# Loads of x ahead of the attributes, and half of the gates computed in the first stage

## The diff under test

In the turns of the first stage the x rows are loaded ahead of the attribute pieces of the same turn. The half of the gates that needs h alone, with its biases, is computed there in two more pieces a turn (`gates0`), copied out by ScalarE and stored to HBM, 768 numbers a node; the store of the turned h falls away. The node update loads these rows instead of the turned h; VectorE adds them to the other half. ScalarE waits for the blank records before its first block, as its gate rows lie where those did.

```diff
         qrows = dram("dst_rows", (NPAD, HID))
         kvrows = dram("kv_rows", (LIVE * P, 2 * HID))
         h0d = dram("h0", (NPAD, HID))
-        h0Td = dram("h0T", (NPAD, HID))
+        h0gd = dram("h0_gates", (NPAD, 3 * HID))
         x1d = dram("x1", (NPAD, HID))
         based = dram("base", (NPAD, HID))
         hTd = dram("hiddenT", (NPAD, HID))
...
         acc1u = at(work, 0, NWIN * HEADS, WIN)
 
 
-        ghT = [at(node, 256 * s, 2, P) for s in range(2)]
-        ghTf = [node[:, 256 * s:256 * s + 256] for s in range(2)]
+        hgate = [ring[:, 3 * HID * s:3 * HID * (s + 1)] for s in range(2)]
+        gate_rows = ring[0:2, 2640:2640 + 3 * HID]
+        ghg = [ring[:, 256 + 3 * HID * s:256 + 3 * HID * (s + 1)] for s in range(2)]
         gh = [node[:, 512 + 256 * s:768 + 256 * s] for s in range(2)]
         gx = [node[:, 1024 + 256 * s:1280 + 256 * s] for s in range(2)]
         aggT = [at(node, 1536 + 256 * s, 2, P) for s in range(2)]
...
                     sp.dma_start(recc[z][:, :, R_ATTR:R_ATTR + ATTR], a["attr"].rearrange("(p c) f -> p c f", p=P)[
                         :, bass.ds(m * CH + s * SCOLS, CH), :]).then_inc(pr_attr[z], 16)
             load_attr(0)
+            sp.dma_start(gate_rows, a["b_gate"]).then_inc(pr["weights"], 16)
             after(pr["x_read"], BLOCKS)
             sp.dma_start(big[R_ATTR:R_ATTR + ATTR, :, :], a["w1_attr"].unsqueeze(1).broadcast_to([ATTR, NWIN0, HID])
                          ).then_inc(pr["weights"], 16)
             load_x_again(0)
             with sp.Fori(1, HALF) as m:
+                load_x_again(m)
                 load_attr(m)
-                load_x_again(m)
             for m in range(HALF, TURNS):
                 load_attr(m)
-            after(pr["weights"], 144)
+            after(pr["weights"], 160)
             barrier(sp, B_PREP)
 
 
...
             barrier(sp, B_E0)
 
 
-            for v, w in ((brz, a["b_ih"][0:512]), (brzh, a["b_hh"][0:512]), (bxn, a["b_ih"][512:768]),
-                         (bhn, a["b_hh"][512:768])):
-                sp.dma_start(v, row_of(w)).then_inc(node_loads, 16)
+            sp.dma_start(bxn, row_of(a["b_in3"])).then_inc(node_loads, 16)
 
             def load_gate(i):
                 for s in range(2):
                     b = i * 2 + s
-                    need_sp(n1["gate_psum"], i, i * 2, s - 1)
-                    sp.dma_start(ghTf[s], rows(h0Td, b)).then_inc(n1_hT[s], 16)
+                    need_sp(n1["n_pre"], i, i * 2, s - 1)
+                    sp.dma_start(ghg[s], rows(h0gd, b)).then_inc(n1_hT[s], 16)
                     need_sp(n1["x1"], i, i * 2, s - 1)
                     for v, t in ((gh[s], h0d), (gx[s], a["x"])):
                         sp.dma_start(v, rows(t, b)).then_inc(n1_in[s], 16)
             pairs(sp, load_gate)
-            after(node_loads, 64)
+            after(node_loads, 16)
             barrier(sp, B_N1)
 
 
...
                     act_.wait_ge(n0["h"], i * 2 + (s + 1))
                     act_.dma_start(rows(h0d, b), hb[s]).then_inc(n0_h[s], 16)
                     act_.wait_ge(n0["hT_psum"], i * 2 + (s + 1))
-                    need(act_, n0["pq_psum"], i, i * 2, s - 1)
-                    need(act_, n0_hT[s], i, 0, i * 16)
+                    need(act_, n0["gate_psum"], i, i * 2, s - 1)
                     hold(act_)
                     sc_.activation(hTf[s], banks[s][:, 0:256], ACT.Copy).then_inc(n0["hT"], 1)
-                    act_.wait_ge(n0["hT"], i * 2 + (s + 1))
-                    act_.dma_start(rows(h0Td, b), hTf[s]).then_inc(n0_hT[s], 16)
 
                     act_.wait_ge(n0["pq_psum"], i * 2 + (s + 1))
                     need(act_, n0_q[s], i, 0, i * 16)
...
                     sc_.activation(qst[s], banks[2 + s][:, 256:512], ACT.Copy).then_inc(n0["pq"], 1)
                     act_.wait_ge(n0["pq"], (i * 2 + (s + 1)) * 5)
                     act_.dma_start(rows(qrows, b), qst[s]).then_inc(n0_q[s], 16)
+                    act_.wait_ge(n0["gate_psum"], i * 2 + (s + 1))
+                    need(act_, n0_hT[s], i, 0, i * 16)
+                    hold(act_)
+                    sc_.activation(hgate[s][:, 0:512], banks[2 + s][:, :], ACT.Copy)
+                    sc_.activation(hgate[s][:, 512:768], banks[s][:, 256:512], ACT.Copy).then_inc(n0["gates"], 1)
+                    act_.wait_ge(n0["gates"], i * 2 + (s + 1))
+                    act_.dma_start(rows(h0gd, b), hgate[s]).then_inc(n0_hT[s], 16)
+            act_.wait_ge(pr["blank"], 16 * ITERS)
             pairs(act_, nodes0)
             for s in range(2):
                 for q in (n0_h, n0_hT, n0_q):
...
             barrier(v, B_E0)
 
 
-            v.wait_ge(node_loads, 64)
-            v.tensor_tensor(brz, brz, brzh, ALU.add).then_inc(n1["vstep"], 1)
-            v.wait_ge(n1["vstep"], 1)
+            v.wait_ge(node_loads, 16)
 
             def update0(i):
                 for s in range(2):
                     b = i * 2 + s
-                    st = Steps(v, n1["vstep"], b, 7, 1)
+                    st = Steps(v, n1["vstep"], b, 6)
                     v.wait_ge(n1["gate_psum"], b + 1)
+                    v.wait_ge(n1_hT[s], i * 16 + 16)
                     hold(v)
-                    v.tensor_tensor(rz[s], banks[2 + s][:, :], brz, ALU.add).then_inc(n1["rz_pre"], 1)
-                    st(v.tensor_tensor(gt, banks[4 + s][:, 256:512], bhn, ALU.add))
+                    v.tensor_tensor(rz[s], banks[2 + s][:, :], ghg[s][:, 0:512], ALU.add).then_inc(n1["rz_pre"], 1)
                     v.wait_ge(n1["rz"], b + 1)
-                    st(v.tensor_tensor(gt, gt, rz[s][:, 0:256], ALU.mult))
+                    hold(v)
+                    st(v.tensor_tensor(gt, ghg[s][:, 512:768], rz[s][:, 0:256], ALU.mult))
                     st(v.tensor_tensor(gt, gt, banks[4 + s][:, 0:256], ALU.add))
                     v.tensor_tensor(cand[s], gt, bxn, ALU.add).then_inc(n1["n_pre"], 1)
                     v.wait_ge(n1["n"], b + 1)
...
                     st(v.bn_stats(stats1[0][:, bass.ds(b, 1), :].rearrange("p a c -> p (a c)"), newx[s]))
                     st.end()
             pairs(v, update0)
-            stats_v(Steps(v, n1["vstep"], 0, 0, 1 + 7 * BLOCKS), stats1, pr["var"], pr["root"], 2)
+            stats_v(Steps(v, n1["vstep"], 0, 0, 6 * BLOCKS), stats1, pr["var"], pr["root"], 2)
             barrier(v, B_N1)
 
 
...
                 for s in range(STREAMS):
                     passed(CH - 1, s).then_inc(pr["hot_free"], 1)
             ranks(0)
-            pe.wait_ge(pr["weights"], 144)
+            pe.wait_ge(pr["weights"], 160)
 
             def turned0(i, s):
                 pe.wait_ge(n0["h"], i * 2 + (s + 1))
...
             def rows0(i, s):
                 pe.wait_ge(n0["hT"], i * 2 + (s + 1))
                 if not isinstance(i, int):
-                    pe.wait_ge(n0["pq"], (i * 2 + (s - 1)) * 5)
+                    pe.wait_ge(n0["gates"], i * 2 + (s - 1))
                 hold(pe)
                 mm(banks[2 + s][:, :], hT[s][:, 0, :], wpq[:, 0, :], start=True, stop=False)
                 mm(banks[2 + s][:, :], hT[s][:, 1, :], wpq[:, 1, :], start=False, stop=False)
                 mm(banks[2 + s][:, :], ones[0:1, :], b1row, start=False, stop=True).then_inc(n0["pq_psum"], 1)
 
+            def gates0(i, s):
+                pe.wait_ge(n0["pq"], (i * 2 + (s + 1)) * 5)
+                hold(pe)
+                for out_, cs in ((banks[2 + s][:, :], slice(0, 512)), (banks[s][:, 256:512], slice(512, 768))):
+                    for k in range(2):
+                        mm(out_, hT[s][:, k, :], wgate[:, 2 + k, cs], start=k == 0, stop=False)
+                    t = mm(out_, ones[0:2, :], gate_rows[:, cs], start=False, stop=True)
+                t.then_inc(n0["gate_psum"], 1)
+
             def node_piece(i, at_):
-                if at_ in (0, 3):
-                    turned0(i, at_ // 3)
-                elif at_ in (2, 5):
-                    rows0(i, at_ // 3)
+                if at_ < 6:
+                    (turned0, rows0, gates0)[at_ % 3](i, at_ // 3)
             assert TURNS == HALF + 1
             ranks(1, lambda m, at_: node_piece(0, at_))
             with pe.Fori(2, TURNS) as m:
...
             def gates(b):
                 s = b % 2
                 pe.wait_ge(n1["aggT"], b + 1)
-                pe.wait_ge(n1_hT[s], (b // 2) * 16 + 16)
                 if b > 1:
                     pe.wait_ge(n1["n_pre"], b - 1)
-                for j, (src, w) in enumerate(((aggT[s], 0), (aggT[s], 1), (ghT[s], 2), (ghT[s], 3))):
-                    mm(banks[2 + s][:, :], src[:, j % 2, :], wgate[:, w, 0:512], start=j == 0, stop=False)
+                for j in range(2):
+                    mm(banks[2 + s][:, :], aggT[s][:, j, :], wgate[:, j, 0:512], start=j == 0, stop=False)
                 mm(banks[2 + s][:, :], cts[s][0:1, :], fb[:, 0:512], start=False, stop=True)
-                for part in range(2):
-                    src = (aggT, ghT)[part][s]
```

(26 more changed lines are left out.)

## What the kernel has to compute

```python
h = relu(layernorm(x))
msg = relu(concat(h[src], h[dst], edge_attr) @ W1.T + b1) @ W2.T + b2
agg = segment_sum(msg, src)
gx = agg @ W_ih.T + b_ih
gh = h @ W_hh.T + b_hh              # needs h alone, not agg
r = sigmoid(gx[r] + gh[r]); z = sigmoid(gx[z] + gh[z])
n = tanh(gx[n] + r * gh[n])
x = x + (1 - z) * n + z * h
# then: layernorm, relu, and three attention layers over the same edges
```

## Baseline

| what | value |
|---|---|
| median of three runs | 4887.58 us |
| the profiled execution: its own time, and its span | 4895.03 us, 4893.3 us |
| PE busy | 3761.1 us (77%) |
| DVE busy | 3283.5 us (67%) |
| POOL busy | 2985.3 us (61%) |
| ACT busy | 1240.5 us (25%) |
| mean granted TensorE clock | 0.892 |

### One profiled run, no edit

One profiled execution on the slowest core, in us unless ns is written; L12 is line 12 of the kernel. 1 busy time (PEld: TensorE's weight loads), 2 busy tenths in 40 slices (PEclk: granted clock), 3 DMA queues, 4 the chain that ended last, 5 costly groups with the idle time before them and its releaser, 6 DMA issues.

```text
span 4893.3 us, 140096 instructions
## 1 busy us (share of the span) xinstructions
PE 3761.1 (77%) x36172; PEld 2922.4 (60%) x36173; DVE 3283.5 (67%) x9313; ACT 1240.5 (25%) x2644; POOL 2985.3 (61%) x3108
## 2 busy tenths in 40 slices
PE   5233323777777897788888888888888989998988
PEld 3111111555555444677777756777777567777776
DVE  9454443566666553488888845888888358888874
ACT  0011100444444212222222222222222222222223
POOL 3455556777777313677777714777776157777751
PEclk7566666788878898999999999999999999999999
DMA  9422222788884213566665034666651356666412
GB/s 373 106 77 76 75 77 69 136 147 140 141 142 87 56 61 103 160 166 177 169 170 149 11 102 137 169 177 167 169 132 27 94 142 172 175 171 170 112 32 68
DMA packets 625196, 621.89 MB, mean 127 GB/s; under 512 B 430254, under 2 KB 490078, under 8 KB 620352
## 3 DMA queue, kind: packets, MB, share of 16 engines
q0 software_dynamic: 196448, 443.25, 33.8%
q1 hardware_dynamic: 417408, 167.04, 14.6%
q10 hardware_dynamic: 11232, 10.23, 0.6%
HBM read 671.77 MB, written 123.01 MB: 162 GB/s over the span
## 4 chain that ended last, share of the span: by engine, by line
PE 49%; issue 15%; POOL 9%; DMA 9%; DVE 9%; ACT 7%; DVEq 1%; ACTq 1%; POOLq 0%; SPq 0%
PE bank L1774 15%; PE bank L1788 7%; ACT side L980 5%; POOL edge_records L699 5%; PE bank L1770 5%; DMA ring<-dst_rows,work 4%; PE bank L1756 4%; POOL ring L721 4%; PE bank L1693 3%; PE bank L1824 3%; DVE work L1337 3%; PE bank L1703 2%; DMA work<-in_x 1%; PE bank L1669 1%; DVE work L1077 1%
## 5 line engine op out<-in xcount | busy, mean ns | idle before, releaser
L784 POOL DMA_INDIRECT ring<-kv_rows,work x1776 | 1772.2, 998 | 589.4 <-issue 450.6
L1774 PE MATMUL bank<-big,side 128*128 x7104 | 1058.9, 282 | 0.0
L1774 PEld LDWEIGHTS bank<-big,side 128*128 128x128 f32 x7104 | 936.3, 192 | 49.8 <-issue 0.2
L721 POOL DMA_INDIRECT ring<-dst_rows,work x592 | 590.7, 998 | 190.0 <-issue 162.3
L1770 PE MATMUL bank<-neg,work 128*128 128x256 bf16 x1776 | 484.3, 273 | 219.7 <-ACT side L980 216.7
L1337 DVE TENSOR_REDUCE work<-bank 128x32 f32<-128x512 f32 x888 | 574.1, 682 | 52.4 <-PE bank L1774 51.0
L1390 DVE TENSOR_TENSOR work<-bank,work 128x1024 f32<-128x1024 f32 x444 | 543.6, 1224 | 15.4
L1756 PE MATMUL bank<-ident,ring 128*128 128x128 f32 x3552 | 510.6, 282 | 47.9 <-DMA ring<-kv_rows,work 34.4
L1361 DVE TENSOR_TENSOR work<-work,bank 128x64 f32 x1776 | 392.9, 221 | 230.2 <-DVE work L1361 102.5
L969 ACT ACTIVATE work<-work 128x64 f32<-128x64 f32 x444 | 113.9, 256 | 1673.0 <-DVE work L1348 1665.5
L1788 PE MATMUL bank<-work,ring 128*64 128x64 f32 x14208 | 513.6, 225 | 22.1 <-DVE work L1361 12.3
(11 more groups left out here) (244 smaller groups left out, 4621.5 us busy)
## 6 DMA issues: line engine op xcount, KB each, us to landing
edge_records<-ring POOLq DMA_DIRECT2D x37, 1024.0 KB, 41.5
work<-edge_records SPq DMA_DIRECT2D x148, 256.0 KB
ring<-kv_rows,work POOLq DMA_INDIRECT x1776
kv_rows<-side SPq DMA_DIRECT2D x75, 256.0 KB, 2.0
work<-edge_packs SPq DMA_DIRECT2D x444, 40.0 KB
hiddenT<-ring POOLq DMA_DIRECT2D x75, 128.0 KB, 2.0
ring<-dst_rows,work POOLq DMA_INDIRECT x592
big<-big SPq DMA_DIRECT2D x36, 256.0 KB, 3.2
```

The lines of the kernel that those rows point to most:

```text
L721: pool.indirect_dma_start(qg[t], None, qrows, bass.IndirectOffsetOnAxis(ap=rec[g][:, k, R_DST:R_DST + 1].bitcast(I32), axis=0), bounds_che ...
L784: pool.indirect_dma_start(kv[t], None, kvrows, bass.IndirectOffsetOnAxis(ap=index[g][:, k:k + 1].bitcast(I32), axis=0), bounds_check=live_ ...
L1774: m = mm(banks[2 + z][:, cs + 8 * WIN * j:cs + 8 * WIN * (j + 1)], kT[k][:, P * j:P * (j + 1)], q, start=False, stop=j == 1)
```

## Expected

Loops of waits, not one busy engine, were taken to set the pace in both stages. About 90 us saved in the first stage and 35 in the update left about 4763 us; forecast 4765, range 4715 to 4820.

## Timing with the edit

Run time went down by 1.7%.

The changed kernel takes 4802.78 us (median of 4 runs, 4800.9 to 4820.2) against 4887.76 us of the kernel before on the same chip; the ratio is 0.9834, with a 95% interval of 0.9811 to 0.9857. 4765 us were forecast, in a range of 4715 to 4820.

The account below looks back on a forecast made before the run.

Parts of the forecast that it names:

- The turn of the first stage: First stage: VectorE's loop about 42 us a turn, above GpSimd's 38; 7 to 8 us saved in 12 turns, about 90 us.
- The update: Node update: the loop through x1's and counts' stores loses 1.85 and 1.06 us a pair, about 35 us over 13 pairs.
- The rival: First stage: gates0 at half clock and ScalarE's copies add 22 us a turn against 18 removed; near 4900 us; slower 0.05.

## Afterwards

### Why the prediction was right, and where it was wrong

**The main cause.** The kernel got faster because x no longer waits behind an attribute load. That edit alone, without moving any gates, took 4734.0 us against 4889.4 before on that chip, more than the whole gain of 85 us; the first stage shrank from 861.1 to 708.4 us, and ScalarE's wait for x in its turns from 332.6 to 1.1 us. Moving the gates gave part of it back: with both, the first stage is 761.3 us long and the kernel takes 4802.8 us. The gates moved without the reorder took 5022.8 us, slower than before.

The time came out 38 us above the 4765 that were forecast, inside the range. That it did is in part luck: the forecast had two terms, some 90 us in the first stage and 35 in the update. The first gave 99.8 us and the second nothing.

**The turn of the first stage: right.** It was forecast at 42 us, from VectorE's loop of 31 and 5.5 us for each of two sets of gate products between rank steps, and GpSimd's 38 as the limit without them. The trace has 40.9 us a turn with waits of 5.5 us, 37.0 us with the reorder alone, where GpSimd no longer waits for VectorE, and 50.0 before.

**The update: wrong.** The step that failed said of the update's loop, from the store of x1 over that of the counts to the gate products and VectorE, that it "holds one set of gates a pair, which loses 1.85 and 1.06 us", 35 us in 13 pairs. The update went from 251.7 to 253.1 us. Two things stood in the place of that gain.

First, there is a second loop of nearly the same length that does not hold TensorE, and it was left when the products went. ScalarE works in order, and the sigmoid of a block stands behind the copy of the next block's counts, which waits for a store that GpSimd issues behind the x1 of the block before. With two products more in each block, whose results nobody reads, TensorE did not stand in the chain and that loop took 8.4 us a block. With the counts stored first, the changed kernel's update fell to 191.0 us and the kernel took 4745.2 us, against 4895.7 of the kernel before beside it. The chain of waits of before showed both the store of the counts and the gate products, as the two limits lay within some 0.3 us a block; the forecast read them as one loop. The same edit in the kernel before took its update from 251.7 to 233.7 us, where TensorE then worked without a gap at 8.15 us a block.

Second, with the products gone TensorE's granted clock in the update fell from 0.93 to 0.59, most of it at the lower of its two levels, 1.2 instead of 2.4 GHz: half of the products took 3.78 us where all had taken 3.70, and the unchanged bias row 2.00 instead of 1.05 us. At that clock TensorE stood in the chain again, and a block took 9.1 us. The two added products brought the clock to 0.93 and the update to 237.5 us. So the clock was worth some 11 to 16 us of the update (the same update took 248.4 us, at a clock of 0.64, with the gates moved and the loads in the old order), and the loop over the counts more: cut, it gave 62 us at a clock of 0.74. The Trainium skill, page "TensorE: Matmul & The Clock Gate", Part 1, gives the two rates; this trace agrees, as the bias row shows. The Trainium skill, page "Perfetto Trace Analysis", section "Identifying the Most-Contended Engine", says that the busy share of matmuls measures badly how near TensorE is to its limit. The trace agrees that it does, if for another reason than the page's, which is that pipelined products look shorter: with less to do at the lower clock TensorE was busy 204.0 of 253 us in that update, with two products more at the higher one 184.6 of 238.

**The rival: it did not come.** It had the gate products run at half clock in the first stage and cost more than the wait. There they ran at full speed, 1.95 us for two products of 512 columns, and VectorE waited 5.5 us for each set, not 11; the mean granted clock from 230 us to the end of the turns was 0.83, and 0.63 before.

**What stays open.** The attention layers, untouched, took 2743 to 2745 us in the three kernels that compute the gates in the update, and 2751 to 2758 us in the five that have them moved. These 6 to 15 us are part of why the whole change stands 69 us behind the reorder alone; 53 of the 69 lie in the first stage. No run tried to tell their cause. Nor did a run put the reorder of the loads and the early store of the counts together without moving the gates. If their gains of 155.4 and 15.8 us add up, which is an estimate, that kernel takes some 4718 us; with the gates moved as well it took 4745.2. So no run shows the moved gates to pay.

### What to carry to other kernels

Where a change has two parts, price each by itself: here one part was worth 155 us and the other took 69 of them back. Before work is moved off an engine, look whether the loop that sets the pace also closes without it: follow each engine's order, not only the data, since an in-order engine ties a block to the next one's wait. Work put between the steps of a ping-pong of two engines is paid in full on that path, though the engine that does it is idle half of the time: with x late the moved gates took a turn from 50.0 to 59.9 us. With x early it was 37.0 to 40.9, as GpSimd's own 37 us hid the rest.

### What was not expected of the hardware

- Less work on TensorE slowed what was left to half speed: granted clock 0.59 instead of 0.93 in the update. More work, never read, made the stage 15.6 us shorter (253.1 to 237.5 us).
- The opposite in the first stage: with the gate products and without the long wait the granted clock was 0.83 instead of 0.63. Neither alone did it: 0.65 with the loads reordered and no gates moved, 0.71 with the gates moved and the loads in the old order.
- The clock did not have to be full for the gain: with the loop over the counts cut, the update took 191.0 us at a mean granted clock of 0.74, 43 us less than the 233.7 of the kernel with all gates in the update, the same cut, and a clock of 0.95.
